# First attention of a two-layer kernel: four result buffers, single maxima between scores, sums over four steps

**Trace summary.** The page is one execution under the profiler, slowest core; times in us unless marked ns, Lnnn a source line. Parts: engine busy times, 40 slices in busy tenths (PEclk is TensorE's granted clock), DMA queues, the critical chain, the costliest instruction groups (busy, mean ns, idle before and its releaser), DMA issues. The chain is left out here.

```text
span 4481.8 us, 84217 instructions
## 1 busy us (share of the span) xinstructions
PE 3649.0 (81%) x28333; PEld 1946.0 (43%) x28335; DVE 2374.4 (53%) x4499; ACT 1656.8 (37%) x3266; POOL 1702.6 (38%) x1117
## 2 busy tenths in 40 slices
PE   6868888998988888888898897762799768897694
PEld 3323344443434343434344443662455434555463
DVE  4457566565656565656566560776511176666202
ACT  2314555555555555555555555110022132111110
POOL 1313454554545454545454555420144332110112
PEclk8978999999999999999999998775699989997797
DMA  4430101111111111111111111210233310001333
GB/s 151 154 113 24 41 25 42 26 40 28 38 30 35 32 34 34 31 37 25 42 26 40 27 26 51 103 48 11 90 90 76 59 34 4 0 0 38 108 100 92
DMA packets 229259, 224.74 MB, mean 50 GB/s; under 512 B 88721, under 2 KB 198546, under 8 KB 222738
## 3 DMA queue, kind: packets, MB, share of 16 engines
q1 hardware_dynamic: 213522, 194.33, 14.7%
q0 software_dynamic: 15360, 25.44, 2.9%
HBM read 138.58 MB, written 80.35 MB: 49 GB/s over the span
## 5 line engine op out<-in xcount | busy, mean ns | idle before, releaser
L692 DVE TENSOR_REDUCE attention_chunk_max<-attention_ps_m 128x1 f32<-128x512 f32 (+3 forms) x2560 | 1386.9, 603 | 892.1 <-PE attention_ps_m L795 451.0
L637 POOL TENSOR_TENSOR attention_probs<-attention_probs 128x1024 f32<-128x1024 f32 (+2 forms) x640 | 1225.9, 1916 | 1281.5 <-PE attention_ps_o L770 1281.5
L670 ACT ACTIVATE attention_probs<-attention_ps_s 128x512 f32<-128x512 f32 (+3 forms) x2560 | 1241.6, 536 | 939.3 <-PE attention_ps_s L745 481.9
L741 PE MATMUL attention_ps_s<-attention_q_stack,attention_k_stack 99*128 99x512 bf16 (+3 forms) x2560 | 836.6, 358 | 176.3 <-ACT attention_probs L670 155.5
L792 PE MATMUL attention_ps_m<-attention_k_stack,attention_q_stack 96*128 96x512 bf16 (+3 forms) x2560 | 811.3, 360 | 152.6 <-DVE attention_chunk_max L692 98.4
L770 PE MATMUL attention_ps_o<-attention_probs,attention_v_head 128*32 128x256 f32 (+1 forms) x9728 | 657.4, 376 | 0.5 <-ACT attention_probs L670 0.4
L792 PEld LDWEIGHTS attention_ps_m<-attention_k_stack,attention_q_stack 96*128 96x128 bf16 x2560 | 248.5, 99 | 524.5 <-DVE attention_chunk_max L692 357.7
L741 PEld LDWEIGHTS attention_ps_s<-attention_q_stack,attention_k_stack 99*128 99x128 bf16 x2560 | 223.2, 98 | 524.1 <-ACT attention_probs L670 259.3
L781 PE MATMUL attention_ps_o<-attention_probs,consts 128*32 128x256 f32 (+1 forms) x5120 | 432.6, 369 | 0.4 <-POOL attention_probs L637 0.4
L770 PEld LDWEIGHTS attention_ps_o<-attention_probs,attention_v_head 128*32 128x32 f32 x9728 | 268.1, 112 | 273.7 <-ACT attention_probs L670 100.4
L781 PEld LDWEIGHTS attention_ps_o<-attention_probs,consts 128*32 128x32 f32 x5120 | 204.4, 113 | 90.3 <-issue 13.5
(11 more groups left out here) (276 smaller groups left out, 3979.6 us busy)
## 6 DMA issues: line engine op xcount, KB each, us to landing
qk_parts<-project_parts SPq DMA_DIRECT2D x64, 384.0 KB, 3.0
heads_out<-attention_results_sb SPq DMA_DIRECT2D x256, 64.0 KB
out_heads<-heads_out SPq DMA_DIRECT2D x8, 2048.0 KB, 7.9
experts_w<-in_f_w SPq DMA_DIRECT2D x16, 1024.0 KB, 8.3
attention_q_stack<-qk_parts SPq DMA_DIRECT2D x32, 384.0 KB
attention_k_stack<-qk_parts SPq DMA_DIRECT2D x32, 384.0 KB
experts_w<-in_e_w SPq DMA_DIRECT2D x24, 512.0 KB, 4.9
v_rows<-project_v SPq DMA_DIRECT2D x8, 1024.0 KB
```

Source lines behind the costliest of these rows:

```text
L637: pool.tensor_tensor(probs[:, to, :, lo:], probs[:, to, :, lo:], probs[:, k % RING_P, :, lo:], ALU.add).then_inc(pair_ok, 1)
L670: act.activation(probs[:, k % RING_P, a, left(k):], ps_s[(2 * k + a) % RING_S][:, left(k):], ACT.Exp, scale=float(DH) ** -0.5).then_inc(pr ...
L692: last = dve.tensor_reduce(chunk_max[:, a, jq, c:c + 1], ps_m[m % RING_M][:, 0:width(m)], AX.X, ALU.max)
L741: last = pe.matmul(psum[:, lo:], ks[at][0:WITH_MAX, a, kb * P:(kb + 1) * P], qs[at][0:WITH_MAX, a, tq * GROUP + lo:(tq + 1) * GROUP], star ...
```

**Timings so far.**

- median of 3 runs: 4490.27 us (4481.56 to 4502.51)
- profiled execution, its own time: 4483.99 us
- span of the profile: 4481.8 us, mean granted TensorE clock 0.902
- busy over the span: PE, DVE, ACT, POOL: 81%, 53%, 37%, 38%

**Task.**

```python
A1 = jnp.einsum('bhqd,bhkd->bhqk', Q1, K1) * scaling
A2 = jnp.einsum('bhqd,bhkd->bhqk', Q2, K2) * scaling
A1 = jnp.where(causal, A1, neg_inf)
A2 = jnp.where(causal, A2, neg_inf)
attn = jax.nn.softmax(A1, -1) - lam * jax.nn.softmax(A2, -1)
O = jnp.einsum('bhqk,bhkd->bhqd', attn, V)
```

**Modification.**

`results` gets four buffers for two, one for each turn of a head; its copy out of `ps_o` moves from the fourth step after a turn's end to the seventh. `probs` gets ten buffers for eight. GpSimd adds each second pair into the first, in place, and the sums' matmuls (`ones`) run once per four steps. TensorE's order changes: a pass's maxima are dealt out in four shares where there were three, mostly one at a time. The split of the maxima works in PSUM instead of `max_rest`.

```diff
-        RING_P, RING_S, RING_M, RING_O = 8, 3, 3, 2
+        RING_P, RING_S, RING_M, RING_O, RING_R = 10, 3, 3, 2, 4
...
-        results = s.sb("results_sb", [P, RING_O, 2, BLOCKS, P], F32)
+        results = s.sb("results_sb", [P, RING_R, 2, BLOCKS, P], F32)
...
+                        if k % QUAD == QUAD - 1:
+
+                            pool.wait_ge(pair_ok, head.n * PAIRS + (k + 1) // PAIR)
+                            first, lo = (k + 1 - QUAD) % RING_P, left(k - 1)
+                            pool.tensor_tensor(probs[:, first, :, lo:], probs[:, first, :, lo:], probs[:, to, :, lo:],
+                                               ALU.add).then_inc(quad_ok, 1)
...
+                slot = turn % RING_R
+                act.wait_ge(stored[slot], (head * (Q_TILES // RING_R) + 1) * (STORES * 16))
                 act.wait_ge(values_ok, head * N_STEPS + LAST[turn] + 1)
-                act.wait_ge(ones_ok, head * PAIRS + (LAST[turn] + 1) // PAIR + RING_P // PAIR)
-                act.activation(results[:, slot], ps_o[slot][:], ACT.Copy).then_inc(taken, 1)
+                act.wait_ge(ones_ok, head * QUADS + (LAST[turn] + 1) // QUAD + AHEAD)
+                act.activation(results[:, slot], ps_o[turn % RING_O][:], ACT.Copy).then_inc(taken, 1)
...
-                        ended = ends(k, 4)
-                        if a == 1 and ended and not (ended[1] and is_first(head)):
+                        ended = ends(k, 7)
+                        if a == 0 and ended and not (ended[1] and is_first(head)):
...
-                        if k % PAIR == 0 and a == 0:
-
-                            act.wait_ge(ones_ok, head * PAIRS + k // PAIR + 1)
+                        if (k - RING_P) % QUAD == 0 and a == 0:
+
+                            act.wait_ge(ones_ok, head * QUADS + (k - RING_P) // QUAD + 1 + AHEAD)
...
                         chain.then(dve.tensor_copy(max_parts[:, 0], psum))
-                        dve.tensor_tensor(max_rest[:], psum, max_parts[:, 0], ALU.subtract).then_inc(max_used, 1)
-                        dve.wait_ge(max_used, after * N_MAX + m + 1 + RING_M)
-                        chain.then(dve.tensor_copy(max_parts[:, 1], max_rest[:]))
-                        dve.tensor_tensor(max_parts[:, 2], max_rest[:], max_parts[:, 1], ALU.subtract)\
-                            .then_inc(parts_ok, 1)
+                        chain.then(dve.tensor_tensor(psum, psum, max_parts[:, 0], ALU.subtract))
+                        chain.then(dve.tensor_copy(max_parts[:, 1], psum))
+                        chain.then(dve.tensor_tensor(max_parts[:, 2], psum, max_parts[:, 1], ALU.subtract))
+                        dve.sem_inc(parts_ok, 1)
+                        dve.sem_inc(max_used, 1)
...
-            def ones(head, pair):
-
-                k = pair * PAIR
+            def ones(head, quad):
+
+                k = quad * QUAD
...
-                pe.wait_ge(pair_ok, head * PAIRS + pair + 1)
+                pe.wait_ge(quad_ok, head * QUADS + quad + 1)
...
-                    third = -(-len(items) // 3)
+                    share = [items[n * len(items) // 4:(n + 1) * len(items) // 4] for n in range(4)]
                     if more:
                         score(head, at, k + 2, 0)
-                        maxima(whose_n, whose_at, items[:third])
                         score(head, at, k + 2, 1)
-                        maxima(whose_n, whose_at, items[third:2 * third])
+                    maxima(whose_n, whose_at, share[0])
+                    if more:
                         score(head, at, k + 3, 0)
                     elif after is not None:
 
                         pe.wait_ge(parts_in, (after + 2) * 48)
-                        maxima(whose_n, whose_at, items[:2 * third])
                         score(after, other, 0, 0)
+                        score(after, other, 0, 1)
+                    maxima(whose_n, whose_at, share[1])
                     values(head, at, k)
                     values(head, at, k + 1)
-                    if k > 0:
-                        ones(head, k // PAIR - 1)
-                    elif not is_first(head):
-                        ones(head - 1, PAIRS - 1)
+                    if k % QUAD == 2 and k > QUAD:
+                        ones(head, k // QUAD - 1)
+                    elif k == 2 and not is_first(head):
+                        ones(head - 1, QUADS - 1)
+                    maxima(whose_n, whose_at, share[2])
                     if more:
                         score(head, at, k + 3, 1)
                     elif after is not None:
-                        score(after, other, 0, 1)
                         score(after, other, 1, 0)
-                    maxima(whose_n, whose_at, items[2 * third:])
+                    maxima(whose_n, whose_at, share[3])
```

More of the change, by code:

```diff
@@ L468 @@
 STEPS = [(turn, tq, kb) for turn, tq in enumerate(TURNS) for kb in range(GT * (tq + 1))]
-PAIR = 2
+PAIR, QUAD = 2, 4
 BLOCKS = GROUP // P // 2
@@ L512, in attention0 @@
         max_parts = s.sb("max_parts", [2 * K_TILES, 3, P], BF16)
-        max_rest = s.sb("max_rest", [2 * K_TILES, P], F32)
         ps_s = [s.ps(f"ps_s{i}", [P, GROUP]) for i in range(RING_S)]
@@ L516, in attention0 @@
         ps_o = [s.ps(f"ps_o{i}", [P, 2, BLOCKS, P]) for i in range(RING_O)]
-        names = ("ready", "score_ok", "prob_ok", "values_ok", "pair_ok", "ones_ok", "max_ok", "max_used", "steps",
+        names = ("ready", "score_ok", "prob_ok", "values_ok", "pair_ok", "quad_ok", "ones_ok", "max_ok", "max_used", "steps",
                  "neg_ok", "parts_ok", "parts_in", "taken")
-        (ready, score_ok, prob_ok, values_ok, pair_ok, ones_ok, max_ok, max_used, steps, neg_ok, parts_ok,
+        (ready, score_ok, prob_ok, values_ok, pair_ok, quad_ok, ones_ok, max_ok, max_used, steps, neg_ok, parts_ok,
          parts_in, taken) = (s.sem(n) for n in names)
         loaded = [s.sem(f"loaded{i}") for i in range(STACKS)]
-        stored = [s.sem(f"stored{i}") for i in range(RING_O)]
+        stored = [s.sem(f"stored{i}") for i in range(RING_R)]
         block = s.engines()
@@ L525, in attention0 @@
         LOADS = len(RUNS[0]) + len(RUNS[1]) + 1
-        PAIRS = N_STEPS // PAIR
+        PAIRS, QUADS = N_STEPS // PAIR, N_STEPS // QUAD
+        AHEAD = 3
         STORES = 2 * 2
@@ L607, in store @@
             def store(head, turn):
-                tile, slot = TURNS[turn - 1], (turn - 1) % RING_O
+                tile, slot = TURNS[turn - 1], (turn - 1) % RING_R
                 h = head - 1 if turn == 0 else head
@@ L619, in store @@
                         results[half * 2 * DV:(half + 1) * 2 * DV:DV, slot, 1]).then_inc(stored[slot], 16)
-            for slot in range(RING_O):
+            for slot in range(RING_R):
                 sp.sem_inc(stored[slot], STORES * 16)
@@ L625, in _ @@
             run(sp, step)
-            for slot in range(RING_O):
-                sp.wait_ge(stored[slot], STORES * 16 * (1 + HEADS * Q_TILES // RING_O))
+            for slot in range(RING_R):
+                sp.wait_ge(stored[slot], STORES * 16 * (1 + HEADS * Q_TILES // RING_R))
         @block.gpsimd
@@ L698, in maxima @@
                                           negate=True).then_inc(neg_ok, 1)
-                        chain = Counted(dve, steps, after * 2)
+                        chain = Counted(dve, steps, after * 4)
                         m = len(MAXIMA)
@@ L724, in _ @@
         def _(pe):
-            pe.sem_inc(ones_ok, RING_P // PAIR)
+            pe.sem_inc(ones_ok, AHEAD)
             pe.wait_ge(ready, 1)
@@ L772, in values @@
                 last.then_inc(values_ok, 1)
-            def ones(head, pair):
-                k = pair * PAIR
+            def ones(head, quad):
+                k = quad * QUAD
                 turn, tq, kb = STEPS[k]
                 psum = ps_o[turn % RING_O]
-                pe.wait_ge(pair_ok, head * PAIRS + pair + 1)
+                pe.wait_ge(quad_ok, head * QUADS + quad + 1)
                 for strip, half, a, block in strips(k):
                     last = pe.matmul(psum[strip:strip + DV, 1, block:], core.c("ones")[:, 0:DV],
-                                     halves(k, a, half, block), start=False, stop=kb == GT * (tq + 1) - PAIR,
+                                     halves(k, a, half, block), start=False, stop=kb == GT * tq,
                                      tile_position=(0, strip), skip_group_check=True)
@@ L853, in step @@
                 if after is None:
-                    ones(head, PAIRS - 1)
+                    ones(head, QUADS - 1)
             run(pe, step)
```

**Estimate beforehand.** TensorE was taken to bound the stage; gains of 5, 4.5 and 1.5 us made 11 us a head, 350 us over 32 heads, less 30 us for GpSimd's lag, giving 4170 us, range 4080 to 4290.

**Outcome.** Run time went down by 8.3%.

| | before | after |
|---|---|---|
| median | 4491.16 us (4481.56 to 4502.51, 4 runs) | 4117.85 us (4111.81 to 4120.87, 4 runs) |
| ratio | 1 | 0.9166, 95% interval 0.9142 to 0.919 |
| profiled execution | 4483.99 us, span 4481.8 us | 4119.81 us, span 4118.0 us |

The kernel became 373 us faster. The forecast was 4170 us, with a range of 4080 to 4290.

The account below looks back on a forecast made before the run.

Parts of the forecast that it names:

- TensorE bounds this stage: In the repeated heads, some 75 us each, TensorE's two large waits come to only 8 us of a head.
- The store: ScalarE's results copy waits for a store, stalling TensorE; with a buffer per turn, 5 us a head is gone.
- Single maxima: Maxima among TensorE's scores: dealt singly, they should halve its 3 us a head wait for VectorE, gaining 1.5 us.
- Halved sums: Sums' matmuls on TensorE, busy 13 us a head: half go, counted as 4.5 us; GpSimd takes 1 us back.
- The load: GpSimd's adds per head: 19 us more on top of 38, making 57 us of a head of about 64.
- the pace in a run of full blocks: Inside full blocks, GpSimd's three adds take 7 us per four steps, while TensorE would take little over 6.
- mostly absorbed by the two passes between the add and its sum and by the diagonal steps: GpSimd's lag behind TensorE in full blocks was to be mostly hidden, costing 1 us a head, 30 us in all.
- The sum: Whole kernel: 11 us a head, 350 us over 32 heads, with 30 us taken back for GpSimd's lag.

**Why the prediction was right, and which terms were off.**

The main cause of the 373 us is two removed waits of TensorE, and not the halved sums. Four result buffers alone, which remove its wait for ScalarE behind a late store, brought 206 us. TensorE's new order, which removes its matmuls' wait for VectorE, brought 174 us more, and with these two alone in the kernel of before the time was 4111.28 us. The whole change has 4117.85 us. All else in it (sums per four steps, a ring of ten, a later copy, the split in PSUM) adds, beside these two, nothing that can be measured.

The table splits a head by the union of TensorE's busy time and the rest, 1000 to 2300 us (to 2230 us in the last kernel, whose stage ends earlier), times the length of a head:

| kernel | time, us | head, us | TensorE busy | TensorE idle |
|---|---|---|---|---|
| before | 4491 | 75.6 | 66.1 | 9.5 |
| before + four buffers | 4285 | 69.2 | 64.9 | 4.4 |
| before + four buffers + new order | 4111 | 63.5 | 62.5 | 0.9 |
| whole change | 4118 | 63.4 | 59.9 | 3.5 |
| whole change, second add half as long | 4014 | 60.7 | 59.7 | 1.0 |

The rows behind the last three lines of the table, in its order (the head of the whole change stands with its result): TensorE's busy time is the first number after the length of the stretch, and the negated maxima, one per head, give the head.

```profile
1000.00:2300.00 1300.00, 1281.16 (x14043) 637.76 (x14045) 941.39 (x1731) 801.09 (x1713) 780.21 (x408) 0.99 0.16 39
1000.00:2300.00 1300.00, 1228.59 (x12387) 580.56 (x12387) 928.94 (x1729) 794.93 (x1712) 1159.10 (x612) 0.98 0.15 39
1000.00:2230.00 1230.00, 1208.98 (x12323) 576.48 (x12325) 924.74 (x1721) 790.14 (x1701) 983.36 (x607) 0.99 0.16 40
```

```profile
L694 DVE TENSOR_REDUCE attention_neg_max<-attention_chunk_max x32: 285/286/288, 348.7 to 2316.1; 128x32 f32<-128x128 f32 x32
...
L700 DVE TENSOR_REDUCE attention_neg_max<-attention_chunk_max x32: 285/286/286, 354.2 to 2236.1; 128x32 f32<-128x128 f32 x32
```

- **"TensorE bounds this stage"** was right: the idle time fell with the two waits, and the head with it.
- **The store, forecast at 5 us a head.** Once per head ScalarE's copy waited for a store to land, and TensorE stood still behind it; a buffer per turn was to remove this. It measured 6.4 us: with four buffers alone the kernel took 4285.35 us. The mechanism was right and the size short. After the 4.97 us of standing still, TensorE worked 4.1 us at a granted clock of 0.52, which the row of the wait doesn't hold. With the stall gone, the mean granted clock of the stretch went from 0.96 to 0.99, and of the 6.4 us some 5.2 came off the idle time and 1.2 off the busy time.
- **Single maxima, forecast at 1.5 us a head.** TensorE was to wait half as long for VectorE when the maxima stand one at a time between the scores. It is the term of the two waits that was mis-sized most: the new order, which holds them, measured 174 us, or 5.4 us a head. The forecast halved the wait in the matmuls' rows (61.2 us in 20 heads, 3 us each) and so couldn't come above 3. That wait went whole. The idle time did fall by those 3.4 us, and the busy time by 2.3 us too. A score matmul has a row of 0.38 us while the next may start 0.22 us later, so a gap of up to 0.16 us hides inside busy time:

```profile
1399.97 0.38 PE L792 MATMUL attention_ps_m<-attention_k_stack,attention_q_stack 96*128 96x512 bf16 x1
...
1400.19 0.38 PE L741 MATMUL attention_ps_s<-attention_q_stack,attention_k_stack 99*128 99x512 bf16 x1
```

The weight loads' waits for VectorE, which show such gaps, fell from 10.2 to 5.2 us a head. Counted from the starts of all score matmuls and mask matmuls in the two traces, the time by which the next matmul starts later than at the closest spacing (the tenth percentile of its kind), while the earlier row still runs, fell from 5.7 to 3.1 us a head; before the matmuls of the maxima alone it fell from 3.2 to 0.4 us. That covers the 2.3 us, though no run separates it. (The Trainium skill, "Perfetto Trace Analysis", Identifying the Most-Contended Engine, says that the matmuls' busy share is not a good measure of how close a kernel is to its peak, because they are pipelined; the traces agree: of the 12 us a head between the kernel before and the one with both parts, some 3.6 us lay inside busy time.)
- **Halved sums, forecast at 4.5 us a head with 1 us taken back by GpSimd.** One sum for four steps was to save TensorE half of these matmuls, and GpSimd's second add was to hold it up little. Beside the two other parts this came to nothing: with sums per two steps in an otherwise whole change the kernel took 4109.12 us. The rest of the change cut TensorE's busy time by 2.7 us a head and raised its idle time by 2.6 us, nearly all of it the wait for GpSimd's second add (45.9 us in 20.5 heads). So the rest saved 2.7 us and not 4.5, and the price was 2.6 us and not 1. The load was forecast well (57 us a head; 1159.1 us busy in 1300 us of heads of 63.4 us is 56.5 us), and so was the pace in a run of full blocks, some 7 us for four steps on GpSimd against some 6 us on TensorE. In the changed kernel the second adds of two neighbouring four steps start 7.08 us apart, and the values matmuls of one such run need 6.03 us for two passes, which are four steps:

```profile
1438.00 2.36 POOL L643 TENSOR_TENSOR attention_probs<-attention_probs 128x1024 f32<-128x1024 f32 x1
...
1445.08 2.35 POOL L643 TENSOR_TENSOR attention_probs<-attention_probs 128x1024 f32<-128x1024 f32 x1
```

```profile
1431.48 1.07 PE L773 MATMUL attention_ps_o<-attention_probs,attention_v_head 128*32 128x256 f32 x16
...
1437.51 1.07 PE L773 MATMUL attention_ps_o<-attention_probs,attention_v_head 128*32 128x256 f32 x16
```

The step that failed is that the lag is "mostly absorbed by the two passes between the add and its sum and by the diagonal steps": 2.2 us a head of it were not absorbed. With the second add half as long, no such wait is left from 1000 to 2230 us, and the kernel took 4014.35 us.
- **The end of the stage** was not in the forecast. After the last negated maxima TensorE has no more maxima to compute, and there GpSimd sets the pace: with both adds it is busy for 91.51 of 98.40 us, where it was busy for 60.35 of 83.40 us before. The second add costs 15 us there, and with the add half as long they are gone. The stretch before the change, after it, and with the add half as long (GpSimd's busy time is the fifth):

```profile
2694.20:2777.60 83.40, 74.80 (x891) 31.12 (x883) 1.88 (x5) 56.96 (x125) 60.35 (x32) 1.00 0.04 10
```

```profile
2309.90:2408.30 98.40, 76.24 (x763) 28.45 (x753) 1.15 (x5) 56.36 (x124) 91.51 (x48) 0.89 0.03 8
```

```profile
2236.40:2317.80 81.40, 69.28 (x759) 27.78 (x751) 1.12 (x4) 56.20 (x124) 76.47 (x48) 0.97 0.04 10
```

- **The sum** was forecast at 320 us and measured at 373 us. It came out near because two errors went against each other: the two waits were sized too small (5 + 1.5 us a head, 208 us, forecast for both, 380 measured) by more than the sums were sized too large (144 - 30 = 114 us forecast, nothing measured). That the time fell inside the range is partly luck.
- **The parts don't add.** Two buffers put back into the whole change cost 64 us, where four were worth 206 us by themselves, because the copy's wait came back smaller: 3.0 us in 12 of 20 heads, where it had been 6.1 us in each. The old order put back cost 100 us, where the new one was worth 174 us, because it takes away TensorE's wait for GpSimd: with the old order and sums per four steps (4218.25 us) no sum waits for GpSimd at all, where in the whole change they wait 2.2 us a head. That kernel is also 67 us below the one with four buffers alone, which has the same order. So the rest of the change is worth 67 us beside the old order and nothing beside the new one, under which TensorE is fast enough to run into GpSimd.

**What to carry to other kernels.**

Follow a stall to its end before pricing it: here a store's late issue held a copy, the copy held the exponentials, and the matmuls came back at half the clock. When TensorE is the bound, look at the waits in the weight loads' rows as well as in the matmuls', because short gaps hide in the busy time of overlapping matmuls (here 10.2 against 3 us a head, of which the better order gave back 5.4). Work moved to another engine was worth something here only where that engine's pace in the densest run of steps, not its mean share, kept up with the pace that the first engine had after the change (7.08 us for four steps against 6.03 us, at a mean share of 89%).

**What had not been expected of the hardware.**

- The issue of one store by SyncE took 20.27 us where the median is 0.65 us, right behind seven loads of a coming head; a like issue in the changed kernel takes up to 18.3 us, and ScalarE's copy no longer waits behind it. Why the issue takes so long is not shown.
- GpSimd's two-input add of f32 takes 0.72, 1.28, 1.80 and 2.35 us for 256, 512, 768 and 1024 elements per partition, which is about 2.1 ns an element and 0.2 us beside. (The Trainium skill, "GPSIMD Engine Reference", 3.1, gives 2.6 cycles an element at 1.2 GHz, an estimate of 2.2 ns; the rows agree.) Half the width in the second add took 1.05 us on average for 1.92 us, and the kernel 104 us less.
